# New instruction orders on all engines of a fused audio layer, with unread filler matmuls on TensorE

## The chip, the cores and the metric

The kernel runs on one core of one Trainium2 chip. The time is the device time of one execution in microseconds (us). Five engines take part, each with its own queue of instructions that it runs in order: TensorE (PE; its weight loads are listed as PEld), VectorE (DVE), ScalarE (ACT), GpSimd (POOL) and SyncE (SP), which here only issues transfers. Semaphores order the engines against each other.

## The reference

An input of 32 sequences of 375 tokens by 256 channels goes through two levels of a strided 8-tap low pass along the tokens (375 to 99), then an attention layer and a feed-forward layer, each behind a layer norm and with a residual:

```python
h = _L0_tok_ref(x, L0_tok_h0)                      # 375 -> 191 -> 99 tokens
h = h + _L0_attn_ref(_layernorm(h, axis=-1), L0_attn_W_qkv)   # softmax(q k^T / 16) v, one head of 256
h = h + _L0_ffn_ref(_layernorm(h, axis=-1), L0_ffn_w1, L0_ffn_b1, L0_ffn_w2, L0_ffn_b2)
# in _L0_ffn_ref, 256 -> 1024 -> 256:
h = float2fix(jnp.einsum('bsd,df->bsf', x, w1) + b1, 8)        # rounded to 1/256
h = pwlin_gelu_basic(h, 8, 8)     # gelu, linear between 33 points on [-4, 4], rounded to 1/256
out = float2fix(jnp.einsum('bsf,fd->bsd', h, w2) + b2, 8)
```

## The kernel before

The 32 sequences are eight groups (`Group` 0 to 7) of four, each packed into 400 columns (`COLS`). At any time three groups are in work, and the code calls them by their distance: `n` = k + 2 is in the low pass and the first layer norm, `f` = k + 1 in the attention, `k` in the up projection and the gelu, `e` = k - 1 in the down projection and the output. Each engine's block has its own functions for the steps and its own written order of calls: `head`, `first_up(0)`, `iteration(k)` for k = 1 to 5, `last_attention(6)`, `last_up(7)`, `last_down(8)`, called by `run` (L246). Within an engine the order of calls is the order of execution, and a `wait_ge` at the head of a step holds all behind it.

The parts that matter here:

- The low-pass matrices are made from the eight taps by masks and sums over 1832 columns (`band_masks`, `band_sums`, L253 to L276): VectorE has 1064 of them and GpSimd 768, and TensorE then multiplies the bands (L1016).
- `head` takes group 0 through attention in two halves of two sequences, in float32 (`half_low_pass` L1170, `half_transposes` L1179, `half_queries` L1187, `half_values` L1194, `half_scores` L1203, `half_transpose_p` L1210, `half_attend` L1218). Beside it the weights are prepared: W_q and W_k are multiplied into one (`product_qk`, L1026), W_v is transposed (L1034), and every weight is split into a high and a low part, from which later matmuls are made in three passes (`three_pass`, L1055). GpSimd squares W1 (L389) for a bound on the size of the activations (`column_norms`, L1047).
- For later groups: `values` (24 matmuls), `queries` (12), `scores` (16 records), `transpose_p`, `attend` (8 records), and per group eight `up_chunk` of six matmuls (L1055) into the two halves of psH. ScalarE's `quantize` (L482) takes each chunk to integers `kq`; so TensorE can be two chunks ahead of it.
- The gelu on halves (q = 0, 1) of a group, 1600 columns each: VectorE's `segments` (L846, `seg` from `kq`) and `rests` (L852, in `kq`), ScalarE's two gelus at the ends of the segment (L488, L489, `g0` and `g1`), VectorE's `slopes` (L857), `rises` (L863) and `lines` (L869), which writes its result over `kq`, and ScalarE's `unquantize` to `gl_h`.
- `down` (L1143, 16 matmuls and one for the bias for each of two output halves d), `round_out` (ScalarE, L503), `transpose_out` (L1160), `finish` (VectorE, L887), and the stores from SP.
- In between each layer norm has statistics on VectorE (`moments_of`, L792 and L798), the root on GpSimd (`inverse_std`, L366 and L372), and the normalization on ScalarE (L431) or VectorE (L805).

## Time and profile before

| | us |
|---|---|
| median of 3 runs | 297.12 (296.96 to 297.17) |
| the profiled execution | 298.32 |
| its span, first to last instruction | 296.2 |
| TensorE matmuls busy | 252.2 (85% of the span) |
| VectorE busy | 217.9 (74%) |
| ScalarE busy | 207.4 (70%) |
| GpSimd busy | 54.8 (18%) |

The span is from the first instruction to the last, and what lies around it is in the execution's time alone. A row of the trace in order of time gives the start, the duration, the engine, the line of the kernel, the operation, what it writes and reads, and in brackets how long the engine was idle before it and who ended that wait. The row of a stretch (start:end) gives its length, the busy time of each engine with the number of instructions, and the clock that TensorE was granted, where 1.00 is 2.4 GHz and 0.50 is 1.2 GHz.

### The profile page before, as it was taken

The page shows a single profiled execution, that of the slowest core. Times are in us where ns is not written, and L with a number is a line of the kernel's source. Part 1 is how long each engine was busy: PE and PEld are TensorE (multiplying, and loading weights), DVE is VectorE, ACT ScalarE, POOL GpSimd, SP SyncE. Part 2 cuts the span into 40 slices and gives each one's busy share as a digit, 9 for nine tenths or more (in the row PEclk, how much of TensorE's full clock was granted, in tenths as well). Part 3 has the DMA queues.
Part 4 walks back from the last instruction along what each step waited for, and adds up shares of the span by engine and source line. Part 5 has one row for each costly group of instructions (what it writes and reads, how often), then busy time and mean ns, then how long its engine had stood idle before and what let it go on. Part 6 is the DMA issues. An engine that isn't in the chain of part 4 may idle for free. (4 is left out here: it accounts for less than half of the span.)

```text
span 296.2 us, 4149 instructions
## 1 busy us (share of the span) xinstructions
PE 252.2 (85%) x1507; PEld 223.2 (75%) x1507; DVE 217.9 (74%) x351; ACT 207.4 (70%) x305; POOL 54.8 (18%) x76
## 2 busy tenths in 40 slices
PE   0699677977979999999999999999999896699661
PEld 0287367766859897989798979897989796599650
DVE  7665752396888897789778977897789588936931
ACT  1155346658799889888988898889888884757530
POOL 7563220041003300330033003300330002000000
PEclk9999959999999999999999999999999999579798
DMA  7985530080062012601360135010001000001012
GB/s 209 297 245 157 159 98 0 7 253 0 2 189 68 2 56 78 181 0 57 81 179 0 55 91 169 2 55 0 2 1 57 0 1 2 0 0 55 2 55 55
DMA packets 21017, 21.63 MB, mean 73 GB/s; under 512 B 921, under 2 KB 20739, under 8 KB 20996
## 3 DMA queue, kind: packets, MB, share of 16 engines
q1 hardware_dynamic: 19977, 20.35, 24.6%
q10 hardware_dynamic: 1019, 1.00, 1.2%
q8 instruction: 13, 0.21, 0.3%
q14 instruction: 8, 0.07, 0.1%
HBM read 18.10 MB, written 3.24 MB: 72 GB/s over the span
## 5 line engine op out<-in xcount | busy, mean ns | idle before, releaser
L1055 PE MATMUL psH<-x_h,w_h 128*128 128x400 f32 x128 | 48.7, 380 | 5.7 <-DVE x_l L693 4.6
L482 ACT ACTIVATE kq<-psH,b_q 128x400 int32<-128x400 f32 x64 | 36.7, 599 | 18.4 <-PE psH L1055 18.1
L1143 PE MATMUL psB<-gl_h,w_h 128*128 128x400 f32 x128 | 46.5, 363 | 2.2 <-ACT gl_h L410 2.2
L1055 PE MATMUL psH<-x_h,w_l 128*128 128x400 f32 x128 | 45.8, 358 | 0.0
L1055 PE MATMUL psH<-x_l,w_h 128*128 128x400 f32 x128 | 45.7, 357 | 0.0
L366 POOL TENSOR_TENSOR vareps<-moments,eps 128x4 f32<-128x4 f32 x14 | 13.0, 930 | 173.2 <-DVE moments L798 173.2
L1143 PE MATMUL psB<-gl_h,w_l 128*128 128x400 f32 x128 | 44.5, 347 | 0.0
L1055 PEld LDWEIGHTS psH<-x_h,w_h 128*128 128x128 f32 x128 | 25.3, 198 | 10.4 <-issue 5.8
L857 DVE TENSOR_TENSOR g<-g 128x1600 f32<-128x1600 f32 x16 | 29.0, 1810 | 4.5 <-ACT g L489 4.5
L410 ACT ACTIVATE gl_h<-kq 128x1600 fp32r<-128x1600 int32 x16 | 24.7, 1541 | 8.9 <-DVE kq L869 8.9
L863 DVE SCALAR_TENSOR_TENSOR g<-kq,g 128x1600 f32<-128x1600 int32 x16 | 29.2, 1822 | 0.9
L488 ACT ACTIVATE g<-seg 128x1600 f32<-128x1600 int32 x16 | 24.6, 1540 | 7.3 <-DVE seg L846 7.2
L869 DVE SCALAR_TENSOR_TENSOR kq<-g 128x1600 int32<-128x1600 f32 x16 | 29.1, 1820 | 0.1
L1143 PEld LDWEIGHTS psB<-gl_h,w_h 128*128 128x128 f32 x128 | 24.5, 191 | 3.0 <-ACT gl_h L410 2.8
L846 DVE TENSOR_SCALAR seg<-kq 128x1600 int32<-128x1600 int32 x16 | 15.8, 988 | 14.1 <-ACT kq L482 14.1
L489 ACT ACTIVATE g<-seg,next_seg 128x1600 f32<-128x1600 int32 x16 | 25.9, 1617 | 0.0
L1055 PEld LDWEIGHTS psH<-x_l,w_h 128*128 128x128 f32 x128 | 25.6, 200 | 0.1
L1055 PEld LDWEIGHTS psH<-x_h,w_l 128*128 128x128 f32 x128 | 25.3, 198 | 0.0
L1143 PEld LDWEIGHTS psB<-gl_h,w_l 128*128 128x128 f32 x128 | 24.4, 191 | 0.2
L1055 PE MATMUL psB<-wv_h,x_h 128*100 128x256 f32 x56 | 16.1, 288 | 3.2 <-DVE x_l L693 3.2
L372 POOL TENSOR_TENSOR rstd<-vareps,minus_half 128x4 f32<-128x4 f32 x14 | 17.1, 1223 | 0.5
L431 ACT ACTIVATE xn<-y,shift,rstd 128x256 f32<-128x256 f32 x28 | 14.5, 591 | 2.4 <-POOL shift L377 2.3
(145 smaller groups left out, 523.4 us busy)
## 6 DMA issues: line engine op xcount, KB each, us to landing
xs<-in_x SPq DMA_DIRECT2D x14, 512.0 KB, 5.9
xs<-in_x SPq DMA_DIRECT2D x7, 448.0 KB, 4.2
xs<-in_x SPq DMA_DIRECT2D x7, 384.0 KB, 7.5
out<-h SPq DMA_DIRECT2D x23, 100.0 KB
g<-in_L_ffn_w SPq DMA_DIRECT2D x2, 1024.0 KB, 9.6
xs<-in_x SPq DMA_DIRECT2D x4, 256.0 KB, 6.8
seg<-in_L_attn_W_qkv ACTq DMA_DIRECT2D x1, 768.0 KB, 6.0
out<-h SPq DMA_DIRECT2D x7, 96.0 KB
```

The lines of the kernel that those rows point to most:

```text
L372: nc.gpsimd.tensor_tensor(rstd[:, n, :], vareps[:, n, :], minus_half[:, :], ALU.pow).then_inc(rstd_ready[n], 1)
L410: return nc.scalar.activation(dst, src, ACT.Copy, scale=scale)
L431: last = nc.scalar.activation(xn[:, 0, b, :], y[:, n.par, b, :], ACT.Identity, scale=rstd[:, 0, b:b + 1], bias=shift[:, b:b + 1])
L482: nc.scalar.activation(kq[:, q, c % HALF, :], psH[:, c % 2, 0:COLS], ACT.Identity, bias=b1_q[:, c:c + 1], scale=QUANT).then_inc(k_ready, 1)
L488: nc.scalar.activation(g0[:, q, :, :], seg[:, q, :, :], ACT.Gelu, scale=1.0 / QUANT)
L489: nc.scalar.activation(g1[:, q, :, :], seg[:, q, :, :], ACT.Gelu, bias=next_seg[:, 0:1], scale=1.0 / QUANT).then_inc(gelu_done, 1)
L846: nc.vector.tensor_scalar(seg[:, q, :, :], kq[:, q, :, :], -SEG, None, ALU.bitwise_and).then_inc(seg_ready, 1)
L857: nc.vector.tensor_tensor(g1[:, q, :, :], g1[:, q, :, :], g0[:, q, :, :], ALU.subtract).then_inc(slope_done, 1)
L863: nc.vector.scalar_tensor_tensor(out=g1[:, q, :, :], in0=kq[:, q, :, :], scalar=QUANT / SEG, in1=g1[:, q, :, :], op0=ALU.mult, op1=ALU.mul ...
L869: nc.vector.scalar_tensor_tensor(out=kq[:, q, :, :], in0=g0[:, q, :, :], scalar=QUANT, in1=g1[:, q, :, :], op0=ALU.mult, op1=ALU.add).then ...
L1055: last = nc.tensor.matmul(dst, lhs(a, c), rhs(b, c), start=(n == 0), stop=(n == len(terms) - 1))
L1143: nc.tensor.matmul(dst, w[:, c, d * P:(d + 1) * P], gl_h[:, c, :], start=(c == 0 and w is w2_h), stop=False)
```

## The change

All written orders are replaced by `opening`, `iteration` and `closing`, on each engine. Waits that stood in the steps of TensorE (for buffers that must be free) now stand as lines of their own in its order. In seven places of that order `keep_busy(dst, count)` puts matmuls of ones with ones into a PSUM bank that is free; nobody reads them. They number 20, 3, 3, 4 and 5 in the opening and 6 and 3 in the closing. Besides:

- VectorE alone makes the bands; GpSimd squares W1 ahead of its copies of the other weights.
- W_qkv is loaded by SP between the two halves of x instead of by ScalarE's queue; the whole `qk` and `wv` lie in `kq` instead of `xn`.
- `lines` writes its result over `seg` instead of `kq`. So ScalarE's next `quantize` waits for `rises` (`line_done`) instead of `unquantize`, and `segments` waits for `unquantize` instead.
- `down` is issued by halves of the gelu as well as of the output; the two gelus, the two splits and the two roundings of a group are single steps that the orders can part.
- `LAST_PARTS` is 2, by which the last group has its gelu in halves like the others.

The core of the diff, first of the steps:

```diff
+            def keep_busy(dst, count):
+                for _ in range(count):
+                    nc.tensor.matmul(dst, ones[:, 0:P], ones[:, :], start=True, stop=True)
...
             def lines(k, q):
-                nc.vector.scalar_tensor_tensor(out=kq[:, q, :, :], in0=g0[:, q, :, :], scalar=QUANT,
-                                               in1=g1[:, q, :, :], op0=ALU.mult, op1=ALU.add).then_inc(m_ready, 1)
+                half, chunks, done, _ = part(k, q)
+                dve.wait_ge(line_done, done)
+                nc.vector.scalar_tensor_tensor(out=seg[:, half, chunks, :], in0=g0[:, half, chunks, :], scalar=QUANT,
+                                               in1=g1[:, half, chunks, :], op0=ALU.mult,
+                                               op1=ALU.add).then_inc(m_ready, 1)
...
             def quantize(k, c):
                 if c % HALF == 0:
-                    after(act, g_ready, 2 * k.n + q - 1)
-                    after(act, kq_split, 2 * k.n + q - 1)
+                    after(act, line_done, 2 * k.n + q - 1)
```

The orders follow as calls; on TensorE most waits between them are not repeated here. TensorE's opening up to its first up chunk:

```diff
+            def opening():
+                keep_busy(psC[:, 0, 0:COLS], 20)
+                lowpass_matrix()
+                transposed_b1()
+                half_low_pass(0)
+                product_qk()
+                transposed_wv()
+                half_low_pass(1)
+                keep_busy(psB[:, 0, 0:COLS], 3)
+                half_transposes(0, 0, psB)
+                half_queries(0)
+                half_values(0)
+                half_transposes(0, 1, psB)
+                half_scores(0)
+                half_queries(1)
+                half_transpose_p(0)
+                half_scores(1)
+                half_values(1)
+                half_attend(0)
+                half_transpose_p(1)
+                second_low_pass(0)
+                half_attend(1)
+                second_low_pass(1)
+                column_norms()
+                keep_busy(psC[:, 0, 0:COLS], 3)
+                half_transposes(1, 0, psC)
+                keep_busy(psC[:, 1, 0:COLS], 4)
+                half_transposes(1, 1, psC)
+                keep_busy(psH[:, 0, 0:COLS], 5)
+                up_chunk(g0, 0)
```

TensorE's iteration, without its waits:

```diff
             def iteration(k):
                 values(f)
                 queries(f)
                 up_chunk(k, 0)
                 up_chunk(k, 1)
                 scores(f)
                 low_pass(n)
                 up_chunk(k, 2)
+                transpose_p(f)
                 up_chunk(k, 3)
-                transpose_p(f)
-                down(e, 0, (0, 1), large_pe[0])
-                attend(f, n.n + 1)
-                down(e, 1, (0, 1), large_pe[0])
+                down(e, 0, 0)
+                attend(f)
+                down(e, 0, 1)
+                down(e, 1, 0)
                 up_chunk(k, 4)
-                transpose_out(e, f.n + 1)
+                down(e, 1, 1)
                 up_chunk(k, 5)
                 transposes(n, 0, psB)
                 up_chunk(k, 6)
-                transposes(f, 1, psC)
                 up_chunk(k, 7)
+                transposes(f, 1, psC)
+                transpose_out(e)
```

VectorE's iteration:

```diff
             def iteration(k):
                 slopes(e, 1)
-                rises(e, 1)
                 row_tops(f)
+                rises(e, 1)
                 lines(e, 1)
-                two_parts(e, 1, large_dve[0])
+                inverse_sums(f)
                 moments_of(n, 0, y[:, n.par, :, :], y_ready)
                 segments(k, 0)
-                rests(k, 0)
-                inverse_sums(f)
                 residual(f)
                 moments_of(f, 1, h1[:, f.ring, :, :], h1_ready)
                 slopes(k, 0)
                 normalize(f)
+                rests(k, 0)
+                remainders(e, 1)
                 rises(k, 0)
                 split_x1(n)
-                finish(e)
                 segments(k, 1)
                 split_x2(f)
                 lines(k, 0)
-                two_parts(k, 0, large_dve[0])
                 rests(k, 1)
+                remainders(k, 0)
+                finish(e)
```

TensorE's closing from the last up chunks of group 7:

```diff
+            def closing():
+                up_chunk(g7, 6)
+                down(g6, 0, 0)
+                up_chunk(g7, 7)
+                down(g6, 0, 1)
+                down(g6, 1, 0)
+                transpose_out(g5)
+                down(g6, 1, 1)
+                pe.wait_ge(q_ready, DC * (NG - 2) + 1)
+                keep_busy(psC[:, 0, 0:COLS], 6)
+                down(g7, 0, 0)
+                down(g7, 1, 0)
+                pe.wait_ge(fin_ready, NG - 2)
+                transpose_out(g6)
+                down(g7, 0, 1)
+                down(g7, 1, 1)
+                pe.wait_ge(fin_ready, NG - 1)
+                keep_busy(psC[:, 0, 0:COLS], 3)
+                transpose_out(g7)
```

VectorE's closing:

```diff
+            def closing():
+                slopes(g5, 1)
+                rises(g5, 1)
+                row_tops(g7)
+                lines(g5, 1)
...
+                normalize(g7)
+                segments(g6, 1)
+                rises(g6, 0)
+                split_x2(g7)
+                lines(g6, 0)
+                slopes(g6, 1)
+                rests(g6, 1)
+                remainders(g6, 0)
+                rises(g6, 1)
+                segments(g7, 0)
+                lines(g6, 1)
+                remainders(g6, 1)
+                rests(g7, 0)
+                slopes(g7, 0)
+                rises(g7, 0)
+                segments(g7, 1)
+                lines(g7, 0)
+                rests(g7, 1)
+                slopes(g7, 1)
+                rises(g7, 1)
+                lines(g7, 1)
+                finish(g5)
+                remainders(g7, 0)
+                remainders(g7, 1)
+                finish(g6)
+                finish(g7)
```

On ScalarE the opening ends with `gelu_here(g0, 0)` ahead of the quantization of chunks 4 to 7 and `gelu_next(g0, 0)` between those of chunks 6 and 7; before, all four gelus of group 0 stood behind them.

## Rows read from the trace of the kernel before

**Rows 1.** Stretches: length, busy PE, PEld, DVE, ACT, POOL, clock, DMA, GB/s
```profile
0.00:70.88 70.88, 50.48 (x283) 38.22 (x283) 43.09 (x101) 32.08 (x66) 24.50 (x44) 0.95 0.53 149
70.88:103.76 32.88, 29.78 (x187) 26.29 (x187) 26.39 (x41) 28.87 (x39) 5.51 (x6) 1.00 0.21 59
103.76:133.28 29.52, 29.07 (x186) 26.54 (x186) 24.63 (x41) 25.57 (x38) 5.51 (x6) 1.00 0.29 79
...
192.34:221.88 29.54, 29.08 (x187) 26.56 (x187) 24.64 (x41) 25.58 (x38) 5.51 (x6) 1.00 0.05 15
221.88:296.20 74.32, 55.63 (x294) 52.51 (x294) 49.87 (x51) 44.20 (x54) 2.70 (x2) 0.89 0.08 23
```
**Rows 2.** In order of time, TensorE: two of its waits in iterations
```profile
83.89 0.45 PE L1055 MATMUL psH<-x_h,w_h 128*128 128x400 f32 x1 [1.04 <-ACT kq L482]
...
103.76 0.36 PE L1055 MATMUL psB<-wv_h,x_h 128*100 128x256 f32 x1 [0.45 <-DVE x_l L693]
```
**Rows 3.** In order of time, VectorE: its waits in the closing and its last instruction
```profile
237.99 0.99 DVE L846 TENSOR_SCALAR seg<-kq 128x1600 int32<-128x1600 int32 x1 [4.23 <-ACT kq L482]
...
264.25 1.00 DVE L846 TENSOR_SCALAR seg<-kq 128x1600 int32<-128x1600 int32 x1 [4.52 <-ACT kq L482]
...
269.38 1.82 DVE L857 TENSOR_TENSOR g<-g 128x1600 f32<-128x1600 f32 x1 [1.97 <-ACT g L489]
...
289.74 1.22 DVE L887 SCALAR_TENSOR_TENSOR h<-psA,h 128x1024 f32<-128x1024 f32 x1 [5.87 <-PE psA L1160]
```
**Rows 4.** In order of time, TensorE, 9 to 36 us, like instructions merged
```profile
11.05 3.89 PE L1170 MATMUL psA<-xs,lowpass 112*32 112x512 f32 x16 [0.45 <-ACT lowpass L410]
14.87 3.16 PE L1026 MATMUL psH<-seg 128*128 128x256 f32 x8
...
19.48 1.52 PE L1187 MATMUL psC<-x,xn 128*128 128x200 f32 x8
20.83 1.89 PE L1194 MATMUL psB<-xn,x 128*100 128x256 f32 x8
...
27.47 1.06 PE L1066 MATMUL psH<-xs,lowpass 112*32 112x512 f32 x8
...
31.68 1.13 PE L1218 MATMUL psA<-vs,probs_t 99*128 99x256 f32 x4
```
**Rows 5.** Stretches of two up chunks each, group 0's first two and group 1's
```profile
39.71:43.85 4.14, 4.14 (x13) 3.99 (x13) 1.44 (x4) 2.55 (x5) 0.50 (x2) 0.50 0.00 0
75.97:78.15 2.18, 2.18 (x13) 2.01 (x12) 2.07 (x2) 2.18 (x3) 0.00 (x0) 1.00 0.00 0
```
**Rows 6.** In order of time, TensorE: three starts after a wait
```profile
39.71 0.67 PE L1055 MATMUL psH<-x_h,w_h 128*128 128x400 f32 x1 [2.20 <-DVE x_l L693]
...
70.88 0.36 PE L1055 MATMUL psB<-wv_h,x_h 128*100 128x256 f32 x1 [0.91 <-DVE x_l L693]
...
257.98 1.97 PE L1160 MATMUL psA<-ident,rounded_t 128*128 128x128 f32 x8 [2.94 <-ACT rounded_t L503]
```
**Rows 7.** In order of time: VectorE's masks of the bands, and TensorE's first matmuls
```profile
1.22 1.26 DVE L258 TENSOR_TENSOR kq<-y,tap_number 56x1064 f32<-56x1064 f32 x1 [1.22 <-POOL y L321]
...
3.16 0.95 DVE L258 TENSOR_TENSOR kq<-y,tap_number 56x768 f32<-56x768 f32 x1 [0.69 <-POOL y L334]
...
9.30 1.29 PE L1016 MATMUL psC<-y 56*112 56x32 f32 x6 [9.30 <-POOL y L276]
```
**Rows 8.** In order of time, 11 to 16 us: half 0's statistics, half 1's load
```profile
13.00 0.20 PEld L1170 LDWEIGHTS psA<-xs,lowpass 112*32 112x32 f32 x8 [1.75 <-DMA xs<-in_x]
...
13.68 0.75 DVE L699 BATCH_NORM_STATS2 stats<-y 128x6 f32<-128x256 f32 x2 [2.23 <-ACT y L410]
...
15.07 0.71 POOL L359 TENSOR_TENSOR rstd<-vareps,minus_half 128x2 f32<-128x2 f32 x1
```
**Rows 9.** VectorE's remainders of two weights by line: count, ns min/median/max, start, shape
```profile
L693 DVE TENSOR_TENSOR qk_l<-xn,qk_h x1: 692/692/692, 19.4 to 19.4; 128x512 fp32r<-128x512 f32 x1
L693 DVE TENSOR_TENSOR wv_l<-xn,wv_h x1: 2370/2370/2370, 20.6 to 20.6; 128x512 fp32r<-128x512 f32 x1
```

More of the change, by code:

```diff
@@ L48 @@
 ONE_PART = 15.9
+LAST_PARTS = 2
 class Group:
@@ new lines, in down @@
+                half, chunks, done, _ = part(e, q)
+                first, stop = half * HALF + chunks.start, half * HALF + chunks.stop
+                pe.wait_ge(g_ready, done)
+                for c in range(first, stop):
+                    for w in (w2_h, w2_l):
+                        nc.tensor.matmul(dst, w[:, c, d * P:(d + 1) * P], gl_h[:, c, :],
+                                         start=(c == 0 and w is w2_h), stop=False)
+                with pe.If(large_pe[0] > 0):
+                    pe.wait_ge(rest_ready, done)
+                    for c in range(first, stop):
+                        nc.tensor.matmul(dst, w2_h[:, c, d * P:(d + 1) * P], gl_l[:, c, :],
+                                         start=False, stop=False)
@@ L1342 @@
+            run(pe, opening, iteration, closing)
 _INS = ["x", "L0_tok_h0", "L0_attn_W_qkv", "L0_ffn_w1", "L0_ffn_b1", "L0_ffn_w2", "L0_ffn_b2"]
```

827 lines of the change are left out of this document (437 added, 390 removed).

## The prediction

> **What bounds the kernel now.** First I read busy time by stage [rows 1]. The span has three parts: an opening of 70.88 us that ends where TensorE starts `values` of group 2, five loop iterations, and a closing of 74.32 us from `values` of group 7. In iterations 2 to 5 TensorE is busy 29.07 of 29.52 us, VectorE 24.63 and ScalarE 25.57: TensorE bounds them, and the 0.45 us that it idles is one wait per iteration, for `x1_l` [rows 1, 2]. The first iteration takes 32.88 us at nearly the same TensorE work, 29.78. In the opening and the closing nobody is full: TensorE is busy 50.48 of 70.88 and 55.63 of 74.32. So second I read, in order of time, what each engine waited for there. In the closing VectorE stands idle 4.23, 4.52 and 1.97 us, each time for ScalarE's quantized chunks or gelu [rows 3]; the chain of waits ends in VectorE's `lines`, ScalarE's `unquantize` and the tail behind them. Third comes the clock. The same low-pass matmuls take 3.89 us for 16 records at 11.05 but 1.06 us for 8 at 27.47 [rows 4]: TensorE begins at the lower level (1.2 GHz). It is granted 0.50, that level, in the first two up chunks as well, after a wait of 2.20 us [rows 5, 6]; eight transposes take 1.97 at 257.98, after a wait of 2.94.
>
> **The bands.** VectorE now computes all five steps on 1832 columns, which VectorE and GpSimd shared; their steps ran against each other and GpSimd's ended last [rows 7]. From 1064 columns in 1.26 us and 768 in 0.95 a line follows: 0.15 us and 1.05 ns a column. The masks still end at 4.11, since the second waits for GpSimd. Then 1832, 916, 458 and 229 columns: 2.07 + 1.10 + 0.63 + 0.39, with four hops of 0.04, make 4.35: ready at 8.45, 0.85 earlier than TensorE's start at 9.30. The ones for the filler (0.4 us by a like memset) fit ahead of the first mask at 1.22. Twenty filler matmuls have the shape of the up matmuls, of which 12 take 4.14 at the lower clock, up to 0.34 each [rows 5]: 6.9 us, and they end by 8.1. They cost nothing: TensorE has nothing else until 8.45.
>
> **The opening up to the first up chunk.** If the clock is up by then, the six small matmuls take some 0.9 instead of 1.29 and the copy 0.36: the first low pass starts at 9.75 instead of 11.05. From there I follow the chain: half low pass 1.06; copy, statistics 0.75, aggregation, GpSimd's root 0.71 and its addition, and a normalization of the statistics' size [rows 8], 3.5 together with hops, so `xn` of half 0 at 14.35. TensorE meanwhile does `product_qk`, 1.75 warm (8 records of 256 columns take 1.89 with the last one's own length) instead of 3.16 [rows 4], `transposed_wv`, and the second half low pass at 13.1. It can't be earlier, as the load of x landed around 13.0 [rows 8]; moving the load of W_qkv to SP's queue between the two halves leaves as many bytes ahead of half 1. Three fillers (0.55) end at 14.75: they lie on the path with 0.4. Transposes and copy 1.0: `half_queries(0)` at 15.85 instead of 19.48, 3.6 earlier [rows 4]. From there to the second `attend` the work on TensorE is the same but for one set of transposes more and one half low pass less; with half a microsecond fewer waits I reach 27.3 instead of 31.68. The chain behind it (residual, moments, root, normalization, transposes, `x2_h`, `x2_l`) took 39.71 - 31.68 = 8.0 [rows 4, 6]; it now also has `moments_of(g1)` (1.8) between two normalizations and the `wv` remainder (0.7), but `w1` work and waits leave it, and I keep 8.0: first up chunk at 35.4, 4.3 earlier. The fillers here (3, 4 and 5, at most 0.9) end before `xn` or `x2_l` are there; without that cover they would cost 2.2.
>
> A price that only runs against it: GpSimd squares W1 now at 17 to 21, under VectorE's normalization of half 1. The row for this is the remainder of W_v, 2.37 us beside GpSimd's squares against 0.69 for that of W_q, the same shape, ahead of them [rows 9]. Full blocking of the normalization would cost 0.9 (it has 1.3 us until TensorE needs it), so I count 0 and keep 0.9. The Trainium skill ("SBUF - State Buffer", "SBUF: two separate sides") calls this port an exclusive lock held for a whole instruction; an instruction with two inputs is held by it, and the trace agrees (2.37 against 0.69); if the normalization, with one, were held for the rest of a square as well, the sum would be 275.4.
>
> **The rest of the opening.** Two up chunks took 4.14 at the lower clock; an equal pair takes 2.18 at the higher one [rows 5]: 2.0 more, 6.3 earlier. Then ScalarE leads: normalization, two quantizations, two splits, `copy_y`, `copy_t`; `softmax(g1)` waits behind `normalize(g2)` and its root and ends at 50.4. Copies 1.0 and 0.6 and `attend` lead to 53.75. VectorE's residual 1.66, moments 1.9, root up to 2.7, normalization 1.4 end at 61.5, beside ScalarE's gelu (table, 1.54), quantizations and splits until 60.4. Transposes 0.9 and the load of the flag, 0.5: `values` of group 2 at 62.9 instead of 70.88 [rows 6], **8.0 gained** (bounds 4.5, if the clock falls and GpSimd's lock bites, and 9.4).
>
> **Iteration 1.** Before, TensorE waited among others 1.04 for a quantization [rows 2], since both gelus of group 0 (four of 1.6) came at the opening's end. Half of them now lie in the opening, and I find each input ready before TensorE gets to it: 29.1, **3.8 gained** (bounds 0 and 4).
>
> **Iterations 2 to 5.** Laid against TensorE's time from `values` = 0: scores end 9.15, row maxima 9.95, softmax 11.25, `rises` and `lines` of the older half 13.7, `unquantize` 15.95, its `down` starts 16.9: 0.95 of cover. `attend` 15.3 to 16.9, residual and moments 20.5, GpSimd 23.2, normalization 24.6, its transposes at 26.9: 2.3 of cover. `split_x1` ends 28.3 and the next `values` starts at 28.7 to 29.1: 0.4 to 0.8 of cover, against 0.45 of waiting now. VectorE loses 2 us before the row maxima, as it is idle 4.9 of 29.5 anyhow. That `lines` writes `seg` frees `kq` one step earlier and removes ScalarE's wait on `unquantize` for the next quantization; `segments` now waits for `unquantize` instead, done 7 us before. `finish` moves behind everything; stores start some 4 us later and the ring of three `h1` has 6 us left. 29.2 each, **1.3 gained** over four (bounds: 1.8 gained, with all idle gone; 4 lost, if that cover is short by the 1.04 of iteration 1 [rows 2] in each).
>
> **The closing.** Its bound becomes VectorE. Its idle time is 10.7 in three rows [rows 3]. In the new order it does `rises`, row maxima, `lines`; `slopes(g6, 1)` stands ahead of group 6's rests, and quantizations of group 7 ahead of ScalarE's unquantizations. I add up from `values` = 0: `lines(g5,1)` 11.8, `moments` 18.2, `split_x2` 26.05, `segments(g7,0)` 33.5 (its chunks at 32.4), `lines(g6,1)` 35.3, `segments(g7,1)` 41.3 (chunks at 39.9), `lines(g7,1)` 49.9 (at 1.82, 0.99 and 1.22 a step [rows 3]). Then `finish(g5)` 1.2, which `transpose_out(g6)` waits for, and it stands ahead of `down(g7,0,1)`: 52.0 instead of 51.5, a new wait of 0.5. Downs 3.3, rounding, transposes, `finish`: 58.4; the stores behind `finish` took 296.2 - (289.74 + 1.22) = 5.24 [rows 3]: 63.6. Hops that I left out, 30 of 0.04: 64.8, **9.5 gained** (bounds: 4.7, if half of VectorE's idle returns, and 10.7). Fillers before `down(g7,0,0)` and the last transposes end before `unquantize` and `round_out`: no cost while these are late; else 1.1 and 0.55.
>
> **Sum.** 62.9 + 29.1 + 4 x 29.2 + 64.8 = 273.6 of span. Around it the profiled run has 298.32 - 296.2 = 2.12, and the median of the runs, 297.12, is 1.2 under that run: 273.6 + 2.12 - 1.2 = **274.5**.
>
> **Rivals.** (1) New waits take the place of the old: iteration 1 stays at 32.88, the others at 29.53, the closing gains half: 3.8 + 1.3 + 4.8 less gained, 284.4. For it: three engines have 25 to 29 of 29.5 us in each iteration, and several covers above are under 1 us. Against it: the idle in opening and closing is of order, not of work. (2) The fillers don't hold the clock. Then opening matmuls cost what they do now: 1.8 (low pass), 1.4 (product), 2.0 (up chunks), and in the closing 9 up matmuls at 0.16 more and up to half of the 1.97 at 257.98 [rows 6], 2.4: 7.6 in all, 282.1. For it: the clock had fallen by 39.71 although two sets of transposes stood between the waits. Against it: the fillers are plain matmuls, like those after which it rose, and in the opening they leave no wait over 1.4 us. (3) Slower than now: the row maxima now stand in VectorE's queue ahead of `rises` and `lines` of the older half, so `scores` (TensorE), `lines` (VectorE), `unquantize` (ScalarE) and `down` (TensorE) form one chain per iteration. If `lines` ended later than I find by over 0.95, the excess is paid six times (five iterations and the closing). 22.6 are to be given back: 3.9 each, so `lines` 4.8 late: 298. Nothing in the rows is that late but iteration 1 (3.4 over). (4) The fillers are in the way: all covers gone, 20 fillers aside, 2.2 + 0.4 + 1.7 = 4.3: 278.8, within the forecast's own range.
>
> **How the numbers follow.** Forecast with (4), 270 to 279: 0.62. Rival 1: 0.18. Rival 2: 0.15. Rival 3: 0.05. The stage bounds taken at their best together give 273.6 - 1.4 - 0.2 - 0.5 - 1.2 = 270.3 of span, 271.2; with the hops left out too, 270. At the other end rival 1's 284.4 stays in, with 0.6 for GpSimd's lock: 270 to 285. Faster by over 0.2% (what a measurement here can tell from no change): 0.94; within it 0.01; slower 0.05.
>
> **What would show it.** `half_queries(0)` near 15.9, first up chunk near 35.4 at granted clock 1.00, `values` of group 2 near 63; iterations of 29.1 to 29.3 with under 0.2 idle before `values`; VectorE without waits over 1 us in the closing and `finish` of group 7 some 58 to 60 us after its `values`. Iterations over 29.6 with waits before `down` or the scores would show rival 1 or 3; a clock of 0.50 anywhere after 9 us, rival 2.

## The result

The changed kernel takes 277.57 us, the median of four runs (276.30 to 278.13), beside 297.1 for the kernel before. The ratio is 0.9337, with an interval of 0.9305 to 0.937. A second measurement gave 278.19 against 298.14, which is 0.9333 (0.9302 to 0.9363). One of the four executions of the run with `attend` moved (below) took 869 us; its ratio is made without that one.

The profiled run took 278.13 us with a span of 276.2. These are its stretches, cut at the starts of `values` as in [rows 1]: the opening, iteration 1, iterations 2 and 5, the closing. The columns are length, busy time of PE, PEld, DVE, ACT and POOL with instruction counts, granted clock, DMA share and GB/s.

```profile
0.00:67.83 67.83, 55.18 (x318) 42.91 (x319) 44.96 (x101) 35.42 (x67) 19.74 (x40) 0.97 0.57 156
67.83:96.63 28.80, 28.74 (x187) 26.69 (x187) 25.79 (x41) 26.67 (x38) 4.87 (x6) 1.00 0.24 67
96.63:125.39 28.76, 28.73 (x186) 26.68 (x187) 24.39 (x41) 25.95 (x37) 4.86 (x6) 1.00 0.30 82
...
182.94:211.70 28.76, 28.73 (x186) 26.67 (x187) 24.40 (x41) 25.94 (x37) 4.86 (x6) 1.00 0.05 15
211.70:276.20 64.50, 52.65 (x303) 49.15 (x303) 49.81 (x51) 42.30 (x52) 2.70 (x2) 0.98 0.09 26
```

Set against the forecast, stage by stage:

| stage | before | forecast | after | missed by |
|---|---|---|---|---|
| opening | 70.88 | 62.9 | 67.83 | 4.9 too little gained |
| iteration 1 | 32.88 | 29.1 | 28.80 | 0.3 more gained |
| iterations 2 to 5 | 118.12 | 116.8 | 115.07 | 1.7 more gained |
| closing | 74.32 | 64.8 | 64.50 | 0.3 more gained |
| span | 296.2 | 273.6 | 276.2 | 2.6 |

TensorE now waits 0.03 us in an iteration instead of 0.45. The closing gave 9.8 us, nearly as much as all the rest together (10.2). The opening gave 3.05 of the 8.0 that were expected, so most experiments go there.

TensorE in the opening of the changed kernel, in order of time (start, length, what, and in brackets the wait ahead of it with its releaser); these answer to [rows 4] and [rows 6]:

```profile
9.79 1.06 PE L1227 MATMUL psA<-xs,lowpass 112*32 112x512 f32 x8 [0.30 <-ACT lowpass L406]
11.50 3.49 PE L1084 MATMUL psH<-seg 128*128 128x256 f32 x8 [0.64 <-DMA seg<-in_L_attn_W_qkv]
14.83 0.60 PE L1093 MATMUL psH<-ident,seg 128*128 128x128 f32 x4
15.42 1.06 PE L1227 MATMUL psA<-xs,lowpass 112*32 112x512 f32 x8
...
18.30 1.59 PE L1246 MATMUL psC<-x,kq 128*128 128x200 f32 x8 [0.64 <-issue]
19.73 1.89 PE L1255 MATMUL psB<-kq,x 128*100 128x256 f32 x8
23.23 0.66 PE L1237 MATMUL psB<-ident,xn 128*128 128x128 f32 x4 [1.61 <-DVE xn L759]
...
32.33 1.13 PE L1279 MATMUL psA<-vs,probs_t 99*128 99x256 f32 x4
...
40.80 0.45 PE L1116 MATMUL psH<-x_h,w_h 128*128 128x400 f32 x1 [0.29 <-DVE x_l L741]
```

The first low pass is where it was forecast (9.75). Then `product_qk` (L1084) waits for its weights and runs at the lower clock: the granted clock is 0.79 in the stretch 10 to 12 us and 0.50 in 12 to 14. The second half low pass is at 15.42 (forecast 13.1), `half_queries(0)` at 18.30 (15.85), the second `attend` at 32.33 (27.3), the first up chunk at 40.80 (35.4). So 2.45 us are lost up to `half_queries(0)`, and another 2.6 between that and the second `attend`. The rest is nearly as forecast: 8.5 to the first up chunk (8.1) and 27.0 from there to `values` of group 2 (27.5).

The second loss has a wait for `xn` in its middle. VectorE and GpSimd there:

```profile
19.23 3.79 POOL L377 TENSOR_TENSOR gl_l<-g 128x1024 fp32r<-128x1024 f32 x2
19.30 3.87 DVE L759 TENSOR_SCALAR xn<-y,moments,rstd 128x256 f32<-128x256 f32 x2 [1.09 <-POOL rstd L345]
```

The normalization of half 1 takes 3.87 us for two instructions, beside GpSimd's squares of W1. That of half 0, beside nothing, takes 0.73.

### The profile page after: what moved, and what is told of

The parts are those of the page before. It is cut to its first block, busy times and chain, and to the rows that moved or that the text cites. A ratio compares the mean times of both kernels' runs of the same rounds, so it can differ in the third digit from the quotient of the medians.

```text
span 276.2 us, 4312 instructions
## 1 busy us (share of the span) xinstructions
PE 251.5 (91%) x1551; PEld 225.5 (82%) x1551; DVE 218.2 (79%) x351; ACT 208.2 (75%) x305; POOL 46.8 (17%) x72
## 4 chain that ended last, share of the span: by engine, by line
PE 70%; DVE 12%; ACT 6%; issue 4%; DMA 3%; POOL 2%; SPq 1%; POOLq 0%; DVEq 0%
PE psH L1116 20%; PE psB L1201 13%; PE psB L1116 7%; PE psC L1116 5%; PE psA L1184 4%; PE psA L1137 4%; PE psC L1170 4%; DMA seg<-in_L_attn_W_qkv 3%; PE psA L1216 2%; PE psC L1146 2%; DVE stats L846 2%; PE psB L1146 2%; DVE g L914 1%; PE psC L1177 1%; PE psH L1084 1%
## 5 line engine op out<-in xcount | busy, mean ns | idle before, releaser
L1116 PE MATMUL psH<-x_h,w_h 128*128 128x400 f32 x128 | 46.3, 362 | 1.6 <-ACT kq L495 1.3
L1116 PE MATMUL psH<-x_h,w_l 128*128 128x400 f32 x128 | 44.1, 345 | 0.0
L1116 PE MATMUL psH<-x_l,w_h 128*128 128x400 f32 x128 | 43.9, 343 | 0.0
L352 POOL TENSOR_TENSOR vareps<-moments,eps 128x4 f32<-128x4 f32 x14 | 15.7, 1124 | 162.2 <-DVE moments L852 162.2
L1116 PEld LDWEIGHTS psH<-x_h,w_h 128*128 128x128 f32 x128 | 24.0, 188 | 7.3 <-issue 4.2
L928 DVE SCALAR_TENSOR_TENSOR seg<-g 128x1600 int32<-128x1600 f32 x16 | 29.1, 1820 | 0.2
L406 ACT ACTIVATE gl_h<-seg 128x1600 fp32r<-128x1600 int32 x16 | 24.5, 1529 | 3.3 <-DVE seg L928 3.3
L1116 PEld LDWEIGHTS psH<-x_l,w_h 128*128 128x128 f32 x128 | 24.1, 188 | 0.0
L892 DVE SCALAR_TENSOR_TENSOR h<-psA,rinv,y 128x256 f32<-128x256 f32 x28 | 11.6, 477 | 8.0 <-PE psA L1184 4.9
L859 DVE TENSOR_SCALAR xn<-h,moments,rstd 128x256 f32<-128x256 f32 x28 | 9.7, 410 | 8.3 <-POOL rstd L358 8.3
```

The costliest lines, as they stand in the source:

```text
L352: nc.gpsimd.tensor_tensor(vareps[:, n, :], moments[:, n, :, 1], eps[:, :], ALU.add).then_inc(vareps_done[n], 1)
L406: return nc.scalar.activation(dst, src, ACT.Copy, scale=scale)
L892: last = nc.vector.scalar_tensor_tensor(out=h1[:, f.ring, b, :], in0=psA[:, b, :], scalar=rinv[:, b:b + 1], in1=y[:, f.par, b, :], op0=ALU ...
L928: nc.vector.scalar_tensor_tensor(out=seg[:, half, chunks, :], in0=g0[:, half, chunks, :], scalar=QUANT, in1=g1[:, half, chunks, :], op0=AL ...
L1116: last = nc.tensor.matmul(dst, lhs(a, c), rhs(b, c), start=(n == 0), stop=(n == len(terms) - 1))
```

## The experiments

### GpSimd's squares

In the first run GpSimd squares W1 behind its two weight copies instead of ahead of them.

```diff
-                square_w1()
                 qk_high()
                 wv_high()
+                square_w1()
```

> GpSimd squares W1 after its two copies of the weights again, as in the kernel before; the rest is the changed kernel. Theory A (GpSimd's squares held up VectorE's normalization of half 1: two instructions took 3.87 us instead of 0.74): the normalization takes 0.7 to 1.1 and ends near 20.2, the transposes of half 1 follow half_values(0) at 21.5 instead of 23.23, and the span falls by 1.6 to 2.5, less what the squares now cost the first remainder of W1 (up to 2, beside the path). Rival B (the normalization is slow for another reason): it still takes over 3 us and the span stays.

Measured: 280.23 us, 0.9424 (0.9385 to 0.9462); slower than the changed kernel. The normalization was freed (1.29 us), and `half_transposes(0,1)` no longer waited. But the next thing in VectorE's queue ran into the squares. VectorE and GpSimd, in order of time, in this run:

```profile
19.34 1.29 DVE L759 TENSOR_SCALAR xn<-y,moments,rstd 128x256 f32<-128x256 f32 x2 [1.09 <-POOL rstd L345]
20.56 1.97 DVE L795 CAST b_h<-b_s 2x256 fp32r<-2x256 f32 x1
22.56 2.00 DVE L799 SCALAR_TENSOR_TENSOR b_parts<-b_h,minus_row,b_s 2x256 fp32r<-2x256 f32 x1
24.49 1.20 DVE L802 TENSOR_REDUCE bound<-b_row 1x1 f32<-1x1024 f32 x1
25.62 0.34 DVE L765 TENSOR_REDUCE top<-psH 128x2 f32<-128x198 f32 x1
```

```profile
20.46 3.83 POOL L377 TENSOR_TENSOR gl_l<-g 128x1024 fp32r<-128x1024 f32 x2
```

Two instructions on two rows of 256 numbers take 2 us each. The row maxima of half 0 start at 25.62, as late as in the changed kernel (25.59), and TensorE, which got to them earlier, waits longer in one piece: 2.75 us instead of 0.94. After it the granted clock is 0.50 from 28 to 32 us. The first matmul behind the wait starts at 27.10, where it was in the changed kernel (27.07); the second `attend` starts at 35.28 instead of 32.33, since the matmuls between run at that clock (`half_scores(1)` 1.90 us instead of 1.11, `half_values(1)` 3.62 instead of 1.89). So a wait taken away turned into a worse one.

In the second run the squares stay behind the copies, and the biases go behind the first remainder of W1, which nobody waits for at that time.

```diff
                 half_normalize(0, 1, y_first)
-                biases()
                 half_tops(0)
                 w1_part(0)
+                biases()
```

> GpSimd's squares of W1 stand behind its two copies, as in the run before this, and VectorE's three instructions on the biases move from ahead of the row maxima of half 0 to behind the first remainder of W1. Theory (GpSimd's two-input squares hold VectorE's instructions on SBUF; what was gained at the normalization was lost at the biases): normalization of half 1 stays at 1.3 us, the row maxima of half 0 start at 22.8 to 24.5 instead of 25.6, TensorE's wait for the first softmax falls from 2.75 us to under 1.5, the first up chunk starts by 39.0 to 40.0 instead of 40.8, and the median falls to 275.5 to 276.8. Rival (the biases were not what held the row maxima; the wait is handed on again, to the remainder of W1 or to the row maxima's own scaling): first up chunk at 40.8 or later, median 277.5 to 280.

Measured: 276.71 us, 0.9284 (0.924 to 0.9329). This interval still overlaps with that of the changed kernel (0.9305 to 0.937); what the edit does is read from the rows. VectorE, with the squares running from 20.98 to 24.76:

```profile
23.53 0.36 DVE L765 TENSOR_REDUCE top<-psH 128x2 f32<-128x198 f32 x1 [2.37 <-PE psH L1264]
23.93 0.85 DVE L769 TENSOR_SCALAR minus_top<-top 128x2 f32<-128x2 f32 x1
24.70 1.21 DVE L741 TENSOR_TENSOR w_l<-g,w_h 128x1024 fp32r<-128x1024 f32 x1
25.83 0.28 DVE L795 CAST b_h<-b_s 2x256 fp32r<-2x256 f32 x1
26.14 0.47 DVE L799 SCALAR_TENSOR_TENSOR b_parts<-b_h,minus_row,b_s 2x256 fp32r<-2x256 f32 x1
```

The biases are back at 0.28 and 0.47 us. The row maxima, which read PSUM, take their usual 0.36 beside the squares. Their scaling of 256 numbers in SBUF takes 0.85 instead of 0.17 and ends with the squares. From `half_queries(0)` to the second `attend` it is 12.11 us instead of 14.03, and 12.10 and 12.09 in the two later runs with this edit: the squares cost the changed kernel 1.9 us on this stretch. The Trainium skill ("SBUF — State Buffer", "SBUF: two separate sides") describes the port that VectorE and GpSimd share as locked for a whole instruction, with the loser fully blocked. The trace agrees: the held instructions end within 0.3 us of a square's end, however short they are.

### The clock and the filler matmuls

All 44 matmuls whose results nobody reads are left out; nothing else is changed.

```diff
-                for _ in range(count):
+                for _ in range(0):
```

> The changed kernel without its 44 filler matmuls; orders, waits and all else stay. Theory A (the gain is of order, the fillers only hold the clock in the opening and the closing): the low pass matmuls and product_qk run at the lower clock, 1.1 and 0.3 us more than now (product_qk already takes 3.49 us of a warm 1.9), the first up chunks at the lower clock 2.0 more, the last transposes and downs up to 2 more; 276.2 of span becomes 279 to 282, and the loop iterations stay at 28.8. Rival B (the fillers are in the way more than they help, since the clock fell before product_qk in spite of them): span falls or stays within 0.5 of 276.2.

Measured: 283.24 us, 0.9528 (0.9499 to 0.9558). The fillers are worth 0.0191 of 297 us, 5.7. TensorE, first and last matmul of the first two up chunks, and `half_queries(1)` ahead of them:

```profile
25.02 2.78 PE L1246 MATMUL psC<-x,kq 128*128 128x200 f32 x8
...
41.94 0.67 PE L1116 MATMUL psH<-x_h,w_h 128*128 128x400 f32 x1 [1.25 <-issue]
...
45.74 0.54 PE L1116 MATMUL psH<-x_h,w_l 128*128 128x400 f32 x1
```

These two chunks take 4.34 us instead of 2.45, and `half_queries(1)` 2.78 instead of 1.54: they run at the lower level of 1.2 GHz (granted clock 0.53 from 24 to 26 us and 0.50 from 42 to 46), and so does the beginning of iteration 1 (30.33 instead of 28.80), which with the fillers happens in some profiles only (below). The closing takes 64.5 us with the fillers and without: its nine are worth nothing here.

Then only the first 20 are left out:

```diff
-                keep_busy(psC[:, 0, 0:COLS], 20)
```

> The 20 matmuls at the start are left out, the other 24 stay. Theory (the first 20 raise the clock only for the first low pass and half of product_qk; what is worth more are the 3, 4 and 5 ahead of the first up chunk): the first low pass matmuls and the bands are cold (about 1.9 us for the low pass instead of 1.06), product_qk starts 0.3 to 0.8 later since it waits for W_qkv until 11.5 anyway, the clock is up again by 20 us, the first up chunk is at 41 to 41.6 at clock 1.00, median 278 to 279. Rival (the first 20 carry the opening's gain): first up chunk after 42.5, median 281 to 283.5, as without any of the 44.

Measured: 278.77 us, 0.9343 (0.9299 to 0.9388), which can't be told from the changed kernel's 0.9337 and 0.9333. The first low pass takes 1.94 instead of 1.06 and `product_qk` 3.78, and the first up chunk is at 42.21, 1.4 us later than in the changed kernel; but it runs at the higher clock. What holds most of the gain are the few fillers ahead of single waits, not the long train at the start.

The reverse: 30 at the start, so that they last until the bands are there.

```diff
-                keep_busy(psC[:, 0, 0:COLS], 20)
+                keep_busy(psC[:, 0, 0:COLS], 30)
```

> The changed kernel with 30 fillers at its start instead of 20, so that they end at about 8.4 us, when the bands are ready, instead of at 6.57. Theory A (the clock fell at 11.4 because TensorE had only short matmuls and waits between 6.57 and 11.50): product_qk stays at the higher clock, about 1.9 instead of 3.49, half_queries(0) starts at 16.7 instead of 18.30, and the span falls by 1 to 1.6. Rival B (the wait for W_qkv and the small matmuls drop the clock anyway): product_qk still 3.2 to 3.5 and the span within 0.5 of 276.2, or up to 0.5 longer if the fillers end after the bands.

Measured: 278.59 us, 0.9386 (0.9361 to 0.941). The fillers ended at 9.12 and the low-pass matrix began at 9.05 instead of 8.57. `product_qk` did run at the higher clock, in 1.99 us from 11.27. TensorE then waited 0.57 us for the second half of x, until 14.27, and `half_queries(0)` started 1.14 earlier than in the changed kernel. The execution with this profile is the fastest of five (276.88); the others took 278.15 to 278.76, and the median shows no gain. In this profile x had landed at 14.1, earlier than in most (next section): with the clock held, x is what comes last.

### The transfers

W_qkv goes back to ScalarE's queue, as before the change; everything else stays.

```diff
             if i == 0:
-                sp.dma_start(wqkv_raw, ...)
...
+            act.dma_start(wqkv_raw, ...)
             act.dma_start(b1_s[:, :], ...)
```

> W_qkv is loaded from ScalarE's queue again, as in the kernel before; the rest is the changed kernel. Theory A (the new place of the load in SP's queue made TensorE wait at 11.50): W_qkv lands by 8, product_qk starts at 10.85 and follows the first low pass without a wait, so the clock holds and it takes 1.9 to 2.4; half_queries(0) near 16.5, span 1 to 2 us shorter. Rival B (the first half of x then lands later, since both loads share the transfer engines): the first low pass waits at 9.8 for x until 10.5 to 11, and the span stays within 0.5.

Measured: 277.76 us, 0.9336 (0.9297 to 0.9376): no difference. `product_qk` no longer waited for W_qkv but ran at the lower clock (3.33 us), and the second half low pass came at 14.96. The first low pass now waited 0.47 us for its own half of x, as the rival had it, though only until 9.96.

The trace has the landing of each transfer. The last one of x's half 1 landed at 13.0 us in before [rows 8] and at 13.1 in this run (issued at 5.18, 7.9 to landing), but at 15.3 in the changed kernel (issued at 6.17, 9.1 to landing), and at 13.7 to 15.5 in all twelve profiles with W_qkv on SP's queue. So the move of W_qkv does delay half 1 of x. In the changed kernel this load and the slow product end together: x is there at 15.3, and TensorE is done with what stands ahead at 15.4. With the clock up, the transfer is late; with the transfer early, the clock was low; each hides what the other would give. Both edits in one kernel were not tried.

How the two vary can be read from other profiles, first of all from a second one of the changed kernel itself, unedited:

> The changed kernel once more, unedited, so that the two versions below can be laid against it on one chip. In eight profiles of it and its variants with attend in its place, the same wait of 2.35 us ahead of the transposes of group 1 (line 1146 of the changed kernel's numbering, at 65 to 71 us) was followed by a granted clock of 1.00 three times and of 0.50 to 0.63 five times, and iteration 1 then took 29.4 to 30.3 us instead of 28.8. Theory (the spread between runs of one kernel is whether that fall comes): runs in two groups, spans near 274.4 and 275.6 to 276.2, median 276.3 to 278.

Measured: 278.19 us (277.62 to 278.81); the six executions lie close together and not in two groups. TensorE, `product_qk` and the second half low pass, and SP's issues of W_qkv and of half 1 of x, in this profile:

```profile
11.61 1.99 PE L1084 MATMUL psH<-seg 128*128 128x256 f32 x8 [0.76 <-DMA seg<-in_L_attn_W_qkv]
...
15.66 1.06 PE L1227 MATMUL psA<-xs,lowpass 112*32 112x512 f32 x8 [1.62 <-DMA xs<-in_x]
```

```profile
3.14 0.45 SPq L285 DMA_DIRECT2D seg<-in_L_attn_W_qkv  x1
3.64 3.59 SPq L282 DMA_DIRECT2D xs<-in_x  x4
```

The same kernel has `product_qk` at the higher clock here, in 1.99 us instead of 3.49, and the second half low pass still starts at 15.66 instead of 15.42, since x is not there. The Trainium skill ("TensorE: Matmul & The Clock Gate", "What's actually happening") says that the number of matmuls at the lower clock varies between runs of one kernel; the trace agrees, with these two profiles. In seven of the profiles after the change the second half low pass waited for x, and it began at 13.79, 14.27, 15.10, 15.44, 15.45, 15.46 and 15.66. In before that load was there at 13.00 [rows 8]. SP's issue of its four transfers took 2.36 us in the profile with 13.79, and 3.06 to 3.59 in the other six; behind W_qkv it ends at 6.0 to 7.2 us, where before all eight of x were issued by 5.82, and by 5.71 in the run with W_qkv back on ScalarE's queue.

### The iterations

In iterations 1 to 5 `attend` goes back behind the second part of the first `down`. Before the change it stood behind the whole first `down`.

```diff
                 down(e, 0, 0)
+                down(e, 0, 1)
                 pe.wait_ge(y_ready, k.n + 3)
                 attend(f)
-                down(e, 0, 1)
                 down(e, 1, 0)
```

> In TensorE's iterations 1 to 5 alone, attend goes back behind the second part of the first down, where it stood before the change (behind the whole first down). Theory (the 0.75 us of each iteration came from attend standing ahead of the second half's down, so that residual, moments, normalization and x1_l, which ends 0.1 us ahead of the next values, come earlier): the eight matmuls delay attend by 1.5 us, residual and x1_l follow, a wait for x1_l of 0.7 to 1.4 us comes back ahead of values, iterations of 29.4 to 30.2 instead of 28.8, the five together 3 to 6.5 us more, median 280 to 284. Rival (the gain came from fewer changes between kinds of matmul on TensorE, and attend's place is covered): iterations of 28.75 to 28.9, median 277 to 278.5.

Measured: 292.32 us, 0.9778 (0.9711 to 0.9845). Iterations 2 to 5 take 31.33 to 31.37 instead of 28.77, more than the 29.53 before the change and more than either theory gave. One of them, with the wait ahead of the `values` that follow, in the profile of this run (stretch and TensorE):

```profile
131.93:163.26 31.33, 29.02 (x186) 26.63 (x187) 24.40 (x41) 25.94 (x37) 4.86 (x6) 1.00 0.27 74
```

```profile
163.26 0.33 PE L1116 MATMUL psB<-wv_h,x_h 128*100 128x256 f32 x1 [1.66 <-issue]
```

VectorE's residual, which needs `attend`, first in the changed kernel and then in this run:

```profile
113.75 1.66 DVE L892 SCALAR_TENSOR_TENSOR h<-psA,rinv,y 128x256 f32<-128x256 f32 x4 [0.77 <-issue]
```

```profile
151.62 1.66 DVE L892 SCALAR_TENSOR_TENSOR h<-psA,rinv,y 128x256 f32<-128x256 f32 x4 [3.33 <-issue]
```

VectorE stands idle 2.56 us longer ahead of the residual, and the iteration is 2.56 longer. The second part of `down` waits 0.66 us for `unquantize`, which puts its first start 0.82 us back, and its eight matmuls with the one for the bias take 1.74 until `attend` starts: 2.56 together. They go through residual, moments, normalization and `split_x1`, which had ended 0.1 us ahead of `values`. In the new order the iteration's gain rests on the place of this one step.

### The gelu line over the segments

The second part of the change is undone: `lines` writes over `kq` again, and `unquantize` and the remainders read it there. A `quantize` into a half of `kq` then has to wait for the `unquantize` of the group before, and ScalarE's order puts these ahead in four places.

```diff
-                after(act, line_done, 2 * k.n + q - 1)
+                after(act, g_ready, 2 * k.n + q - 1)
+                after(act, m_split, 2 * k.n + q - 1)
...
-                quantize(g7, 4)
                 gelu_here(g7, 0)
                 gelu_next(g7, 0)
-                quantize(g7, 5)
                 unquantize(g6, 1)
+                quantize(g7, 4)
+                quantize(g7, 5)
```

> The second part of the change undone: the gelu line is written over kq again, not over the segments, and unquantize and the remainders read it there; so each quantize into a half of kq waits for the unquantize of the group before, as it did, and ScalarE's order has unquantize ahead of quantize in four places (each iteration's first, and three in the closing) since it would block itself otherwise. Theory (the rewritten order of the closing rests on it): iterations 28.8 to 29.1, the closing 66 to 68 instead of 64.5, since group 7's chunks 4 to 7 are quantized 1.5 to 3 us later, behind the unquantization of group 6; median 1.5 to 4 us above the unedited kernel. Rival (kq was free in time anyway): closing 64.5 to 65, median within 0.6.

Measured: 283.5 us, 0.9534 (0.9488 to 0.9581), more than was expected. Iterations 2 to 5 are 28.77, as with the change. The closing takes 70.17, 5.7 more. The closing of this run as one stretch, and VectorE's longest wait in it:

```profile
211.43:281.60 70.17, 55.10 (x304) 51.67 (x303) 49.92 (x51) 42.95 (x53) 1.21 (x2) 0.92 0.08 24
```

```profile
258.08 1.00 DVE L901 TENSOR_SCALAR seg<-kq 128x1600 int32<-128x1600 int32 x1 [5.52 <-ACT kq L496]
```

VectorE waits 5.52 us for group 7's last chunks. TensorE waited 4.71 us for a `quantize` ahead of them, which stood behind both gelus of group 7's first half and `unquantize(g6, 1)`, and after that wait its granted clock was 0.50 from 252 to 256 us:

```profile
250.93 0.70 PE L1115 MATMUL psH<-x_h,w_h 128*128 128x400 f32 x1 [4.71 <-ACT kq L496]
```

So in the iterations the write over `seg` is worth nothing, and in the closing 5.7 of the 9.8 us are lost without it in this order: by the order that it no longer allows, and by the clock that falls in the long wait. Another order with the line over `kq`, such as one with the second gelu behind the `quantize`, was not tried, and could lose less.

### A version that beats both

In eleven profiles the wait of 2.35 us ahead of the transposes of group 1, at the end of the opening, was there with the same matmuls ahead of it. In four of them the granted clock stayed at 1.00, in seven it fell, and iteration 1 took 0.6 to 1.5 us more. Ten fillers go into that wait.

```diff
                 up_chunk(g0, 7)
+                keep_busy(psC[:, 0, 0:COLS], 10)
                 transposes(g1, 1, psC)
```

> Ten more matmuls whose result nobody reads, in the wait ahead of the transposes of group 1 at the opening's end (2.34 us idle; ten cover about 1.9). Theory (that wait lets the clock fall in some runs, at a cost of 0.6 to 1.6): iteration 1 at 28.8 us, the granted clock 1.00 over the transposes, and the slower of the runs gone: median 0.5 to 1.0 below the unedited kernel beside it, spread of the runs under 0.6 but for the opening's own. Rival (the fall is set by the work before it, or by something outside the kernel): the same median within 0.4 and the same spread.

Measured: 278.22 us, 0.9332 (0.9298 to 0.9366), the same as the unedited kernel beside it. Iteration 1 took 28.79, but so it did in the unedited kernel's profile. In the profile of this run the clock fell elsewhere, at the first up chunks (4.00 us instead of 2.45), though five fillers end 0.29 us ahead of them. The run shows no gain, and its executions still spread over 2.1 us.

Together with the squares and the biases in their new places:

> The version with GpSimd's squares behind its copies and VectorE's biases behind the first remainder of W1, and the ten matmuls at the opening's end. Its first up chunk came at 39.46 instead of 40.80, with product_qk started 0.43 later by the load, but iteration 1 fell into the low clock in its profiled run (30.31). Theory (the two causes add up): first up chunk at 39 to 39.5, iteration 1 at 28.8, span 273 to 274.3, median 1.2 to 2.2 us below the unedited kernel beside it. Rival: what is gained up to the first up chunk is lost before values of group 2, which ScalarE then sets; median within 0.6 of the unedited kernel.

Measured: 275.64 us (274.19 to 277.65), 0.9246 (0.9205 to 0.9287), against 0.9333 (0.9302 to 0.9363) for the unedited kernel in the same measurement. That is 2.5 us less, more than either side had expected, and the lowest median of the study; from the run with the squares and biases alone (0.924 to 0.9329) the interval can't tell it, so a part of the ten fillers in it is not shown. The first up chunk is at 38.56, 2.24 earlier than in the changed kernel: 0.31 of it stands ahead of `half_queries(0)`, 1.94 behind it, which is the squares' part. `values` of group 2 is at 65.62. With 30 fillers at the start in place of the ten, the median is higher, though the intervals overlap:

> The run with the squares behind the copies and the biases behind the first remainder of W1, and with 30 matmuls instead of 20 at the start, so that the clock is held until the bands are there. Theory (the opening's shortfall is the clock at 10 to 15 us plus GpSimd's hold on VectorE, and the two add up): product_qk in 2.0 us at a granted clock of 1.00, the first up chunk at 38.0 to 39.0, median 274.5 to 276. Rival (the load of the second half of x lands too late for either to matter): the second half low pass no earlier than 14.2, the first up chunk within 0.5 of the run with the biases moved and 20 matmuls, and the same median within 0.6.

Measured: 277.46 us, 0.9314 (0.9265 to 0.9363). `product_qk` took 1.99 us; TensorE then waited 1.34 for x, until 15.45; the rival's reading, that the load of x decides this place, holds. Its other two numbers were narrowly missed: the first up chunk, at 38.92, is 0.54 earlier than with 20 fillers, and the median 0.75 higher.

## Why the prediction was right or wrong

**The sum.** 274.5 was forecast and 277.57 came: 19.5 us gained instead of 22.6. The span missed by 2.6, and what lies between the profiled run and the median was 0.56 instead of the 1.2 taken. That the total came so near is in part luck: the opening fell 4.9 short, and the other stages gave 2.3 more than forecast. In three of the four stages the gain lies outside the bounds given for it: 3.05 against 4.5 to 9.4 in the opening, 4.08 against at most 4 in iteration 1, 3.05 against at most 1.8 in iterations 2 to 5.

**The opening** is the term that was mis-sized: 8.0 forecast, 3.05 measured. Its first two steps hold, the bands (the last one starts at 8.12 and takes 0.39, so 8.51 against 8.45) and the first low pass. The step that failed first is "the second half low pass at 13.1". Three things were wrong in it. The fillers were taken to hold the clock until `product_qk`. All twenty were priced at 0.34 us each; in the profile they start every 0.33 us at first, but every 0.18 from the tenth on, so that they end at 6.57. Then 2.00 us of waiting follow, and the product takes 3.49 us, not 1.75. The load of W_qkv, now issued at 3.14, lands at 11.46, and this wait was left out. And the move of W_qkv was priced at nothing since it "leaves as many bytes ahead of half 1"; half 1 landed at 15.3 instead of 13.0, and in no profile after the change was the second half low pass at 13.1. 2.45 us went here. The slow product and the late load each account for nearly all of it, so it can't be divided between them; raising the clock alone (the 30 fillers) or moving the load alone gave none of it back in the median.

The second step that failed is the price of GpSimd's squares: "I count 0 and keep 0.9". They cost 1.9, as the runs with squares and biases moved show. The case that the prediction set beside its sum, a held normalization, is the one that came, but at twice its 0.9: each of the two instructions was held by one of the two squares. The step gave the normalization 1.3 us of cover; the wait was 1.61 nevertheless, and behind the normalization the biases and row maxima came late as well. The remaining 0.65 of this stretch is the "half a microsecond fewer waits" that did not come. From there on the forecast was 0.1 us off in sum.

**Iteration 1**: 4.08 gained, 3.8 forecast. TensorE is busy 28.74 of its 28.80 us, as the step had it; that the gelus moved into the opening are the cause is argued, as no run puts them back alone. **Iterations 2 to 5**: 3.05 gained, 1.3 forecast. All of TensorE's idle time went, as in the best bound, and TensorE's own work fell too, from 29.07 to 28.73, where I had left it as it was. The groups by line and shape show it: `queries`' first kind of matmul had a mean of 370 ns and has 346, the transposes of group f 280 and now 272, and the first kinds of the up and down projections, 16 each, are 5 and 6 ns shorter:

```profile
L1116 PE MATMUL psC<-x_h,qk_h 128*128 128x400 f32 x4 | 1.4, 346 | 0.0
...
L1146 PE MATMUL psC<-ident,xn 128*128 128x128 f32 x8 | 1.0, 272 | 0.0
```

One chain does run through each iteration, but not that of rival 3 (scores, `lines`, `unquantize`, `down`), where `unquantize` ends 0.76 us ahead of its `down`, against 0.95 worked out. It is the one that the step followed from `attend` through residual, moments and normalization to `split_x1`: moving `attend` cost 2.56 us an iteration. Its cover is 0.1 us, not the 0.4 to 0.8 that I worked out; that this was enough is luck.

**The closing**: 9.82 gained, 9.5 forecast. VectorE's steps come 0.1 us earlier to 0.9 later than the sum had them: `lines(g5,1)` ends 11.72 after `values` (11.8), `segments(g7,1)` 41.97 (41.3), `lines(g7,1)` 50.72 (49.9), and the 1.2 for hops covers that. The last rows of TensorE's and VectorE's part, which answer to [rows 3]:

```profile
263.60 1.09 PE L1216 MATMUL psA<-ident,rounded_t 128*128 128x128 f32 x8 [1.70 <-DVE h L945]
```

```profile
264.73 1.23 DVE L945 SCALAR_TENSOR_TENSOR h<-psA,h 128x1024 f32<-128x1024 f32 x1 [1.19 <-PE psA L1216]
269.80 1.23 DVE L945 SCALAR_TENSOR_TENSOR h<-psA,h 128x1024 f32<-128x1024 f32 x1 [3.84 <-PE psA L1216]
```

The new wait behind `finish(g5)` is there, 1.70 us ahead of `transpose_out(g6)`; the part of `down` behind it could not have begun before 263.99, when `unquantize` ended, so about the 0.5 that I had counted is lost by it (it begins at 264.45). VectorE's three long waits of before are gone: between 224 and 262 us it waits at most 1.18 at a time. What the prediction did not see is how much of this hangs on the write over `seg`: it named the freed `kq` for the iterations, where it is worth nothing, and the closing loses 5.7 us without it in the order tried. What the rest of the closing's gain comes from was not taken apart.

**The rivals.** New waits (284.4) did not come; but for the one in the closing that the sum had, the waits that came are in the opening. The loss of the clock (282.1) came in part: the opening shows granted clocks of 0.50 after 9 us, which was named as its sign. Without any filler the time is 283.24, near what this rival gave, but not by its terms: it had 2.4 us of the closing in it, where there is no loss, and nothing for iteration 1, where the profile shows 1.5. Fillers in the way (278.8): the three ahead of `half_transposes(0,0)` do cost about 0.6, as `half_queries(0)` starts at 17.70 without them and at 18.30 with them; no more was seen.

## What to carry to other kernels

A long instruction of GpSimd on SBUF belongs beside work of VectorE that nobody waits for: moving it alone moved the wait to the next short step in the queue and cost 2.6 us, and moving both gave 1.3 us at the first up chunk. Where a step is delayed by two things at about the same time (here a low clock and a late transfer), an experiment on one of them can leave the median where it was, and a sum that counts on one must ask when the other is over. Before a step is called covered, its cover should be read to a tenth of a microsecond: `attend`, with 0.1, decided 2.56 us per iteration.

## What was not expected

- Instructions with a single SBUF input were held by GpSimd's squares like those with two: 128 x 256 normalizations, 3.87 us for two instead of 0.73; a cast of 2 x 256 numbers, 1.97 instead of 0.28; a scaling of 128 x 2, 0.85 instead of 0.17. The row maxima, which read PSUM, were not (0.36).
- One and the same wait of 2.35 us, behind the same matmuls, was followed by a granted clock of 1.00 in four profiles and by 0.50 in seven. In the stretches of 2 us from `values` of group 2, in the run with squares and biases moved:

```profile
66.50:68.50 2.00, 2.00 (x12) 2.00 (x13) 2.00 (x2) 1.97 (x2) 0.00 (x0) 0.63 0.00 0
68.50:70.50 2.00, 2.00 (x11) 2.00 (x11) 2.00 (x2) 1.80 (x2) 0.00 (x0) 0.52 0.04 8
```

and in the changed kernel, where the like two stretches are at the higher level:

```profile
67.83:69.83 2.00, 2.00 (x17) 2.00 (x18) 2.00 (x2) 1.97 (x2) 0.00 (x0) 1.00 0.04 8
69.83:71.83 2.00, 2.00 (x16) 2.00 (x15) 2.00 (x2) 2.00 (x3) 0.00 (x0) 1.00 0.00 0
```

- The issue of four transfers of 192 to 256 KB on SP's queue took 1.87 us for half 0 of x and 2.36 to 3.59 for half 1, behind the 768 KB of W_qkv. With W_qkv on ScalarE's queue it took 2.16 and 2.28. What holds the issue was not tried.
- Early in the run the granted clock and the durations don't agree: without the first 20 fillers the profile gives 1.00 from 8 to 16 us, where `product_qk` took 3.78 us, and the profile before gives 1.00 there too, where the first low pass took 3.89 us [rows 4]. The levels of these stretches are read from the durations.
